# Memory attention with the two heads of a couple in opposite row halves

## What was changed

Two heads of a couple now share 128 rows: in the segment that is worked on, one head's rows lie in the lower half and the other's in the upper half. The reads are split in 64-column stationary tiles for queries and for keys; the updates become 64-row tiles that alternate between the row halves; scores and weighing lose their masked blocks and are done in 64x64 blocks. The softmax of a pair is masked, lowered by its maxima and divided by its sums on VectorE for all four heads at once, with one exponential on ScalarE between. The deltas, the mix and the memory's share of the output take fewer and wider instructions. Weighing moves to after the next pair's first read, and the output projection has a PSUM region of its own. The projection of values is split by head of a couple, and ScalarE copies it in three pieces. Cut to its core:

```diff
@@ TensorE @@
                 if kind == "v":
-                    at = slice(half * P, (half + 1) * P)
-                    for k in range(KD):
-                        for i, (x, w) in enumerate(((keyed_hi, w_h), (keyed_hi, w_l), (keyed_lo, w_h))):
-                            last = pe.matmul(bank, x[b][:, k, at], w[:, k, :], start=(k == 0 and i == 0),
-                                             stop=(k == KD - 1 and i == 2))
+                    for a in range(2):
+                        at = slice((1 - a) * SEG, (1 - a) * SEG + P)
+                        out = bank[:, a * HALF:(a + 1) * HALF]
...
-                for hh in range(G):
-                    mm = pe.matmul(scores_ps[:, hh, :], q_t[b][:, hh, p, :], k_t[b][:, hh, p, :], start=True, stop=True)
+                for i in range(COUPLES):
+                    for seg in (EVEN, ODD):
+                        for a in range(2):
+                            at = (2 * i + BLOCK[seg][a]) * SEG
+                            mm = pe.matmul(scores_ps[HALF_ROWS[a], at:at + SEG], q_t[b][:, i, a, p, seg, :], k_t[b][:, i, a, p, seg, :],
+                                           start=True, stop=True)
...
-                for h in range(G):
-                    last = pe.matmul(read_ps[:, h // 2, (h % 2) * (DH + 1):(h % 2 + 1) * (DH + 1)],
-                                     sigma[x.b][:, h, x.p, SIGMA_OF[seg]], memory[:, h, :], start=True, stop=True)
+                for i in range(COUPLES):
+                    for a in range(2):
+                        pe.matmul(read_of(query_read(BLOCK[seg][a], i))[HALF_ROWS[a], :], sigma_q[x.b][:, i, a, x.p, seg, :],
+                                  memory[:, a, i, :], start=True, stop=True)
+                for i in range(COUPLES):
+                    for rows in range(2):
+                        a = HOME[seg][rows]
+                        last = pe.matmul(read_of(key_read(i))[HALF_ROWS[rows], :], sigma_kt[x.b][:, i, x.p, PLACE[a][seg], :],
+                                         memory[:, a, i, :], start=True, stop=True)
...
-                for h in range(G):
-                    last = pe.matmul(update_ps[:, h, :], sigma_k[rows, h, :], neg_delta[rows, h, :], start=True, stop=True)
+                for i in range(COUPLES):
+                    for half, rows in enumerate(HALF_ROWS):
+                        last = pe.matmul(update_ps[:, half, i, :], sigma_k[rows, seg, i, :], neg_delta[rows, i, :], start=True, stop=True)
...
+            def attend(n, h, b, p):
+                for i in range(COUPLES):
+                    for a in range(2):
+                        for home, rows in enumerate(HALF_ROWS):
+                            seg = HOME[a][home]
+                            mm = pe.matmul(out_ps[HALF_ROWS[a], home, i, :], probs_t[rows, i, a, :], v_rest[b][rows, p, seg, i, :],
+                                           start=True, stop=True)
...
+                if not x.first:
+                    attend_wait(x.n - 1, *x.before)
                 retrieve(x, EVEN)
+                if not x.first:
+                    attend(x.n - 1, *x.before)
                 next_unit(0)
+                update(x.n, EVEN)
...
-                for hh in range(G):
-                    mm = pe.transpose(turn_ps[:, hh, :], probs[:, hh, :], core.ident[:])
+                for i in range(COUPLES):
+                    mm = pe.transpose(turn_ps[:, i, :], probs[:, i, :, :].rearrange("p b c -> p (b c)"), core.ident[:])
...
-                for hh in range(G):
-                    head = slice(hh * DH, (hh + 1) * DH)
-                    mm = pe.matmul(out_ps[:, head], probs_t[:, hh, :], v_rest[x.b][:, x.p, head], start=True, stop=True)
@@ ScalarE @@
-                for hh in range(G):
-                    e = act.activation(probs[:, hh, :], probs[:, hh, :], ACT.Exp, bias=neg_max[:, hh:hh + 1],
-                                       accum_out=row_sum[:, hh:hh + 1])
-                retrieval(x.n, EVEN)
+                lowered.wait(act, x.n)
+                act.activation(probs[:], probs[:], ACT.Exp, scale=DH ** -0.5).then_inc(exps_ready.sem, 1)
...
-                retrieval(x.n, ODD)
                 probs_turned.wait(act, x.n)
...
+                read_memory(x.n)
@@ VectorE, one pair @@
+                lower(x.n)
+                retrieval(x, EVEN)
                 if not x.first:
                     mix(x.n - 1)
                 next_weights(0)
-                retrieval(x, EVEN)
+                update(x, EVEN)
                 next_weights(1)
-                update(x, EVEN)
+                normalise(x.n)
                 if not x.first:
                     att_part(x.n - 1, (x.slot - 1) % 4)
                 next_unit(0)
                 next_weights(2)
                 retrieval(x, ODD)
                 next_unit(1)
-                probs_ready.wait(dve, x.n)
-                dve.reciprocal(inv_sum[:], row_sum[:]).then_inc(inv_sum_ready.sem, 1)
+                update(x, ODD)
                 if x.has_next_pair:
                     score_max(x.n + 1)
-                update(x, ODD)
+            def normalise(n):
+                flat = probs[:].rearrange("p i b c -> p (i b) c")
+                exps_ready.wait(dve, n)
+                dve.reduce_sum(row_sum[:], flat, AX_X).then_inc(sum_ready.sem, 1)
+                sum_ready.wait(dve, n)
+                dve.reciprocal(inv_sum[:], row_sum[:]).then_inc(inv_sum_ready.sem, 1)
+                inv_sum_ready.wait(dve, n)
+                dve.tensor_tensor(flat, flat, inv_sum[:].unsqueeze(2).to_broadcast([P, G, SEG]),
+                                  ALU.mult).then_inc(probs_ready.sem, 1)
```

More of the change, by code:

```diff
@@ L325, in phase_memory_attention @@
         W = G * DH
+        COUPLES = G // 2
         raw = first_weights.tiles
@@ L330, in phase_memory_attention @@
         beta_heads = m.sb("beta_heads", [HEADS, 2, DH])
[L331 to L338, removed]
@@ L348, in phase_memory_attention @@
[L348 to L352, removed]
+        beta, beta_rest = m.sb("beta", [P, COUPLES, DH]), m.sb("beta_rest", [P, 2, COUPLES, DH])
+        mask = m.sb("mask", [P, SEG])
+        TRIPLE = 3 * SEG
+        keyed_hi = [m.sb(f"keyed_hi{b}", [P, KD, 2, TRIPLE], F32R) for b in range(2)]
@@ new lines, in phase_memory_attention @@
+        keyed_lo = [m.sb(f"keyed_lo{b}", [P, KD, 2, TRIPLE], F32R) for b in range(2)]
+        q_t = [m.sb(f"q_t{b}", [P, COUPLES, 2, 2, 2, SEG]) for b in range(2)]
+        k_t = [m.sb(f"k_t{b}", [P, COUPLES, 2, 2, 2, SEG]) for b in range(2)]
+        sigma = [m.sb(f"sigma{b}", [P, 2, COUPLES, 2, 4, SEG]) for b in range(2)]
+        sigma_q = [s[:, 0].rearrange("p i a (t s) c -> p i a t s c", t=2) for s in sigma]
+        sigma_kt = [s[:, 1] for s in sigma]
+        v = [m.sb(f"v{b}", [P, 2, 2, COUPLES, DH]) for b in range(2)]
@@ new lines, in phase_memory_attention @@
+        v_rest = [m.sb(f"v_rest{b}", [P, 2, 2, COUPLES, DH]) for b in range(2)]
+        z_step = [m.sb(f"z_step{b}", [P, COUPLES, 2, 4]) for b in range(2)]
+        exp_min = m.sb("exp_min", [P, 2, W])
+        memory = m.sb("memory", [P, 2, COUPLES, DH + 1])
+        probs = m.sb("probs", [P, COUPLES, 2, SEG])
+        row_max, row_sum, inv_sum = (m.sb(n, [P, G]) for n in ("row_max", "row_sum", "inv_sum"))
+        probs_t = m.sb("probs_t", [P, COUPLES, 2, SEG])
+        sigma_k = m.sb("sigma_k", [P, 2, COUPLES, DH])
@@ L353, in phase_memory_attention @@
+        inv_den = m.sb("inv_den", [P, 2, 3])
+        neg_delta = m.sb("neg_delta", [P, COUPLES, DH])
+        from_memory, weighted_memory, att = (m.sb(n, [P, 2, COUPLES, DH]) for n in ("from_memory", "weighted_memory", "att"))
         att_hi, att_lo = m.sb("att_hi", [P, HEADS, P], F32R), m.sb("att_lo", [P, HEADS, P], F32R)
@@ L496, in key_order @@
                 s = src[:, :, cols(c, HALF)].rearrange("p k (t s c) -> p k t s c", t=2, s=2)
[L497 removed]
+                d = dst[:].rearrange("p k t (s c) -> p k t s c", s=3)
                 for k in range(KD):
[L499 to L500 removed]
+                    for to in range(3):
+                        last = pool.tensor_copy(d[:, k, :, to, :], s[:, k, :, (to + 1) % 2, :].bitcast(F32))
                 if part == 1:
@@ L591, in turn_sigma @@
                 if p == 0:
-                    keys_copied.wait(pe, h)
+                    sigma_ready.wait(pe, h)
                 probs_t_ready.wait_before(pe, n)
-                for hh in range(G):
-                    mm = pe.transpose(turn_ps[:, hh, :], sigma_kt[b][:, hh, p, :], core.ident[:])
+                for seg in (EVEN, ODD):
+                    for i in range(COUPLES):
+                        keys = sigma_kt[b][:, i, p, 2 * seg:2 * seg + 2, :].rearrange("p a c -> p (a c)")
+                        mm = pe.transpose(turn_ps[:, seg * COUPLES + i, :], keys, core.ident[:])
                 mm.then_inc(sigma_turned.sem, 1)
@@ L621, in turn_att @@
                 att_ready.wait(pe, n)
-                for h in range(G):
```

(92 more changed lines are left out.)

196 lines of the change are left out of this document (104 added, 92 removed).

## The computation

```python
x = x + _layernorm(_L0_attn_ref(_layernorm(x, axis=-1), ...), axis=-1)

def step(carry, seg):                    # one segment of SEG = 64 rows, per head
    mem, z = carry
    qq, kk, vv = seg
    sigma_q = jax.nn.elu(qq) + 1.0
    scores = jnp.einsum('bhsk,bhtk->bhst', qq, kk) / scale
    scores = jnp.where(causal_mask, scores, -jnp.inf)
    att_dot = jax.nn.softmax(scores, axis=-1) @ vv
    att_mem = sigma_q @ mem / (sigma_q @ z)
    sigma_k = jax.nn.elu(kk) + 1.0
    delta = vv - sigma_k @ mem / (sigma_k @ z)
    mem_new = mem + jnp.einsum('bhsk,bhsv->bhkv', sigma_k, delta)
    z_new = z + sigma_k.sum(axis=-2, keepdims=True).transpose(0, 1, 3, 2)
    att = beta * att_mem + (1.0 - beta) * att_dot
    out = att.reshape(Bsz, SEG, H * DV) @ Wo
    return ((mem_new, z_new), out)
```

## The kernel as it stood

| what | value |
| --- | --- |
| time, median of 3 | 1918.83 us (1916.08 to 1939.04) |
| profiled execution | 1921.18 us, its span 1919.5 us |
| TensorE matmul / weight load busy | 1670.0 us (87%) / 1294.4 us (67%) |
| VectorE / ScalarE / GpSimd busy | 1205.9 (63%) / 1133.6 (59%) / 496.6 us (26%) |
| first to last read of the probabilities' scores | 61.8 to 919.7 us |

### Profiler output for the unedited kernel

One profiled execution on the slowest core, in us unless ns is written; L12 is line 12 of the kernel. 1 busy time (PEld: TensorE's weight loads), 2 busy tenths in 40 slices (PEclk: granted clock), 3 DMA queues, 4 the chain that ended last, 5 costly groups with the idle time before them and its releaser, 6 DMA issues. The chain is left out here.

```text
span 1919.5 us, 37228 instructions
## 1 busy us (share of the span) xinstructions
PE 1670.0 (87%) x12688; PEld 1294.4 (67%) x12688; DVE 1205.9 (63%) x3197; ACT 1133.6 (59%) x2700; POOL 496.6 (26%) x814
## 2 busy tenths in 40 slices
PE   2899999999999999999589993588998999968887
PEld 2899988998989989899467782343343333327776
DVE  5777777777767877777445533576677888423442
ACT  3776777667667777777254431055576778854332
POOL 1222222222222222222153322132225111133322
PEclk9999999999999999999789996567698999988998
DMA  4000001000100000000221224922020000000000
GB/s 133 34 4 3 3 13 38 4 3 10 42 5 2 2 13 6 4 3 3 87 67 34 87 75 135 158 71 35 2 35 2 2 2 2 2 9 1 12 12 23
DMA packets 40836, 56.55 MB, mean 29 GB/s; under 512 B 5024, under 2 KB 26944, under 8 KB 40384
## 3 DMA queue, kind: packets, MB, share of 16 engines
q1 hardware_dynamic: 36416, 44.87, 8.0%
q10 hardware_dynamic: 4256, 9.57, 2.9%
HBM read 37.37 MB, written 16.79 MB: 28 GB/s over the span
## 5 line engine op out<-in xcount | busy, mean ns | idle before, releaser
L1816 DVE TENSOR_REDUCE att_maxima<-att_rows_ps 128x2 f32<-128x1024 f32 (+3 forms) x320 | 335.2, 1064 | 103.4 <-PE att_rows_ps L1707 51.5
L1807 ACT ACTIVATE att_probs<-att_keyed_ps 128x512 f32<-128x512 f32 (+3 forms) x640 | 306.7, 532 | 118.7 <-PE att_keyed_ps L1728 105.2
L534 POOL TENSOR_TENSOR mem_weighted_memory<-mem_from_memory,mem_beta 128x512 f32<-128x512 f32 x64 | 81.5, 1273 | 585.9 <-ACT mem_from_memory L731 585.9
L1747 PE MATMUL att_out_ps<-att_probs,values_v_ones 128*32 128x256 f32 (+1 forms) x2304 | 195.2, 414 | 4.3 <-ACT att_out_t L1795 3.6
L1707 PE MATMUL att_rows_ps<-stacks_k,stacks_q 48*128 48x512 f32 (+3 forms) x640 | 141.9, 439 | 43.4 <-DMA stacks_q<-q_parts 21.0
L1728 PE MATMUL att_keyed_ps<-stacks_q,stacks_k 50*128 50x512 f32 (+3 forms) x640 | 161.8, 502 | 16.7 <-ACT att_probs L1807 13.3
L731 ACT ACTIVATE mem_from_memory<-mem_read_ps,mem_inv_den 64x128 f32<-64x128 f32 x512 | 144.1, 356 | 42.6 <-DVE mem_inv_den L830 39.6
L1728 PEld LDWEIGHTS att_keyed_ps<-stacks_q,stacks_k 50*128 50x128 f32 x640 | 64.6, 199 | 153.8 <-ACT att_probs L1807 137.7
L606 PE MATMUL mem_read_ps<-mem_memory,mem_sigma 128*128 128x129 f32 x1024 | 141.5, 280 | 21.9 <-DVE mem_memory L851 16.6
L616 PE MATMUL mem_update_ps<-mem_neg_delta,mem_sigma_k 64*128 64x128 f32 x1024 | 148.3, 285 | 2.4 <-DVE mem_neg_delta L835 2.3
L835 DVE SCALAR_TENSOR_TENSOR mem_neg_delta<-mem_read_ps,mem_inv_den,mem_v 64x128 f32<-64x128 f32 x512 | 146.5, 348 | 5.6 <-DVE mem_inv_den L830 1.0
(11 more groups left out here) (280 smaller groups left out, 4421.9 us busy)
## 6 DMA issues: line engine op xcount, KB each, us to landing
q_parts<-front_parts SPq DMA_DIRECT2D x24, 256.0 KB
k_parts<-front_parts SPq DMA_DIRECT2D x24, 256.0 KB
stacks_k<-k_parts ACTq DMA_DIRECT2D x6, 768.0 KB, 37.2
stacks_q<-q_parts SPq DMA_DIRECT2D x4, 768.0 KB, 10.5
in_x<-L_attn_x SPq DMA_DIRECT2D x4, 512.0 KB, 5.5
raw_k<-L_attn_Wk SPq DMA_DIRECT2D x4, 512.0 KB, 5.0
raw_q<-L_attn_Wq SPq DMA_DIRECT2D x4, 512.0 KB, 5.7
raw_v<-L_attn_Wv SPq DMA_DIRECT2D x4, 512.0 KB, 6.4
```

The source lines that it names most:

```text
L1747: last = pe.matmul(out_ps[2 * HD * i:2 * HD * (i + 1), low:high], v_ones.weights(kb, side * PAIRS1 + 2 * g + hp), probs[:, s % 3, hp, side ...
L1807: act.activation(probs[:, s % 3, i // SIDES, i % SIDES, off:CHUNK], keyed_ps[:, (G * s + i) % 3, off:CHUNK], ACT.Exp, scale=HD ** -0.5).th ...
L1816: dve.reduce_max(maxima[:, :, hp, r, kc], rows_ps[:, place_of["rows", 2 * t + hp] % 2, :, 0:width], AX_X).then_inc(rows_read, 1)
```

## Timing with the edit

Change in run time: -4.1%.

The changed kernel took 1850.34 us in the median of 4 runs (1848.87 to 1881.5), where the kernel before, timed beside it, took 1926.84 us (1916.08 to 1939.04): a ratio of 0.9593, with a 95% interval of 0.9521 to 0.9664, so faster by more than 2%. On a second chip it took 1862.7 us against 1912.94, a ratio of 0.975 (0.9673 to 0.9827): faster too, but whether by more than 2% stays open.

The account below looks back on a forecast made before the run. TensorE was taken to bound the memory attention. Savings of 2.2 us a pair, 141 us, less 45 us of waits, left 96 us, less a few for longer copies of the values: 1826 us, range 1765 to 1900.

Parts of the forecast that it names:

- TensorE as the limit: Memory attention: TensorE bounds it, busy for 834.49 of 868.00 us, against 632.74 on VectorE and 612.19 on ScalarE.
- Tiles in halves overlap: Memory attention: tiles in different array halves run at once; updates save about 1.0 us a pair, scores and weighing 0.5 each.
- The reads stay level: Reads of the memory: twice as many, at unchanged cost; without overlap they would add 2.0 us a pair.
- the sum: Memory attention on TensorE: savings of updates, scores, weighing and two dropped transposes, 2.2 us a pair, 141 us in all.
- 0.7 us a pair, 45 us, of new waits: TensorE waits for VectorE's line before the ODD delta, at the probabilities' turn and values' unit; 45 us off the gain.
- The rival, shorter VectorE and ScalarE work: Memory's chain: fewer, wider VectorE and ScalarE instructions bring the gain; posed with the experiments, 1865 us or less, no chance given.

## Looking back

### Why the prediction was right in direction and range, and too high in its gain

Forecast were 1826 us, within 1765 to 1900, a gain of 93 us on 1918.83; measured were 1850.34 us, a ratio of 0.9593 (0.9521 to 0.9664) to the kernel before. By the medians of that comparison the gain is 77 us (1926.84 to 1850.34), on a second chip 50 us (1912.94 to 1862.7). In the memory attention itself, from the first to the last read of the memory (the stage), it is 56 us, from 866.0 to 810.0. So the time came within 24 us of the forecast in part by luck: some 20 us of the first comparison's gain lie outside the stage, where hardly anything was changed.

**The main cause.** The memory attention is bound by TensorE, and TensorE's stream got shorter because matmuls in different row or column halves of its array run at the same time. With nothing changed but the four update matmuls of a segment, put all into one row half, their eight records went from 0.65 us back to 1.08, the stage from 810.0 to 862.3 us (866.0 before the change; up to 12 of these 52 us by a lower granted clock, 58 by the updates' own groups, less some waits), and the kernel to a ratio of 1.0056 (1.0002 to 1.011) with the kernel before. With the same matmuls merely in another order inside their groups, the gain went as well (863.9 us in the stage, ratio 0.9998), while the other engines did the same work.

**TensorE as the limit: right.** It was busy for 834.49 of 868.00 us before and is busy for 757.42 of 797.00 us now, and both runs above changed nothing but its stream.

**Tiles in halves overlap: right, a little less than assumed.** The prediction took this from the later attention, whose column tiles of 32 overlap. It put the updates at 1.0 us saved a pair, scores and weighing at 0.5 each, two dropped transposes at 0.2. Measured from start to start, where no wait stands between: 0.86 for the updates (twice 1.08 to 0.65), 0.47 for the scores (0.99 to 0.52), 0.3 for the weighing (0.89 to 0.60), 0.2 for the transposes. That is 1.8 us a pair against 2.2. The Trainium skill's page "TensorEngine Tiling (Array Packing)", section "Tiling Modes", says that tiles work independently and can load weights and multiply in parallel, and its section on the theoretical speedup gives up to 2 times where one dimension is at most 64. By the rows the updates got 1.08 / 0.65 = 1.7 times faster, so the trace agrees with the first, and with the second as a bound.

**"The reads stay level": the first step that failed.** Twice as many 64-column reads were taken to cost as much as before, since two run at once. They cost 1.04 us a segment against 0.89, 0.30 us a pair or 19 us in all.

**The groups that the sum left out: the second.** The ledger of the stage counts each record of TensorE from its start to the start of the next one, so a wait stands with the group ahead of it:

| group of matmuls | forecast saving, us | before, us | after, us | measured saving, us |
| --- | --- | --- | --- | --- |
| updates | 64 | 141.0 | 82.5 | 58.5 |
| weighing | 32 | 84.4 | 51.2 | 33.2 |
| scores | 32 | 62.7 | 53.5 | 9.2 |
| transposes of the probabilities | 13 | 28.0 | 15.6 | 12.4 |
| transposes of att | 0 | 36.3 | 31.9 | 4.4 |
| reads | 0 | 119.1 | 134.9 | -15.8 |
| projection units of k | 0 | 96.1 | 119.3 | -23.2 |
| projection units of q and v | 0 | 182.4 | 198.0 | -15.6 |
| transposes of sigma | 0 | 31.1 | 37.1 | -6.0 |
| output projection | 0 | 84.9 | 86.4 | -1.5 |

Saved are 118 us and lost 62, which leaves the 56. The units of q and v and the transposes of sigma, 22 us dearer, had no place in the sum. In a pair TensorE now goes 9 times from one tile shape to another (128x128, 128x64, 64x128, 64x64), where it went 4 times, and at each of these places the gap to the next group's first record is 0.20 to 0.21 us where nothing waits, against mostly 0.11 to 0.12 between full tiles. Five more at 0.09 us are 29 us in the stage. With scores and transposes dealt out in turn, six more changes a pair cost at least 0.12 us each, which would make it 38. These changes were not taken out one by one; they lie in the rows of the reads, of k, q and v, and of sigma. The Trainium skill's page "TensorEngine Tiling (Array Packing)", section "Key Properties", states that a change of tiling mode, unlike a change of tile, drains TensorE. The wider gaps, and the 1.99 us against 1.11 for transposes and scores dealt out in turn, agree with it.

**0.7 us a pair, 45 us, of new waits: in the wrong place, and too many.** The prediction said that TensorE would wait for VectorE at the transposes of the probabilities and at the values' unit. It hardly does: 0.6 us at the first and 2.4 us at the second in the whole stage, and VectorE came down to 8.9 us a pair. TensorE waits ahead of a pair's first (EVEN) read and ahead of its EVEN update. Beyond the shortest gap at each place, the wait ahead of the EVEN read went from 28 to 21 us; it stood behind the weighing and now stands behind the scores, which is why the scores' row shows only 9 us. Ahead of the EVEN update it went from 2 to 14, inside the row of k. With some 7 us more where a group of heads changes, waits grew by about 12 us and not 45. The profile's own list shows less at these two places, since it counts only what lies behind a matmul's modelled end. Which wait holds the EVEN read stays open: the profile names no engine for most of it.

**The rival, shorter VectorE and ScalarE work: worth less, and not the cause.** The kernel before, with its deltas, its shares of the memory and its mix cut to the changed kernel's size, was 1.0% faster (ratio 0.9898, 0.984 to 0.996), 28 us in the stage, 21 of them in the wait ahead of the EVEN read. In the changed kernel this work was as short in the runs that lost the gain.

### What to carry to other kernels

Where TensorE is full and its matmuls use 64 rows or 64 columns, lay the operands so that independent ones fall into opposite halves: the updates went from 1.08 to 0.65 us for the same matmuls. Count the changes of tile shape that this brings, and group matmuls by shape: here one change cost 0.09 us by the single gaps and 0.12 or more in the reordered transposes and scores, and halves that were split for the reads paid nothing (0.89 to 1.04 us). Check the overlap in the trace by records of two halves that start at the same moment, and a group's price from its start to the next group's start, not by busy time, which reads 95 or 96% either way.

### What the runs showed of the hardware that was not expected

Matmuls of different halves did not start in program order: with the reads reordered to all of the lower half first, records of the upper half started beside records of the lower half that stood before them (L629 at 412.33 beside L633 at 412.33, 412.44 and on), four records ahead of their place. That fits what the orders cost, though it was not tested by itself: updates, with four records a half, overlapped as well in either order (0.65 us), and groups of eight a half did so only in part (reads, 1.53 against 1.04 us) or, for the scores, hardly (0.92 against 0.52 us).

A VectorE operation with both inputs in SBUF was held up while GpSimd ran a multiplication: the subtraction of the maxima took 1.13 us in the median beside it, 0.475 when moved away from it, and 0.42 at best. The masking just ahead of it, of the same size but with one input in PSUM, took 0.42 us beside such a multiplication too. The Trainium skill's page "SBUF — State Buffer", section "SBUF: two separate sides", says that the two engines share a pair of ports as an exclusive lock. The trace agrees: a subtraction that started at 406.56 us beside a multiplication of 406.24 to 407.51 ended at 407.79, shortly after it.

The later attention, which no kernel here touched, ran in very different times at different granted clocks. Its main stretch, by the busy times in windows, in a profile of the reordered kernel, the changed kernel's second and its first:

```profile
1257.00:1684.00 427.00, 394.64 (x3920) 163.28 (x3924) 310.94 (x330) 319.33 (x669) 104.90 (x277) 0.93 0.07 14
```

```profile
1196.00:1638.00 442.00, 412.36 (x3932) 169.65 (x3932) 311.65 (x330) 319.65 (x670) 105.17 (x278) 0.89 0.07 15
```

```profile
1198.00:1663.00 465.00, 437.51 (x3920) 177.42 (x3924) 310.85 (x331) 320.75 (x669) 104.90 (x277) 0.83 0.07 15
```

The same work takes 427, 442 and 465 us at a mean granted clock of 0.93, 0.89 and 0.83 (the third column from the right), each a mean of stretches at 2.4 and at 1.2 GHz. Between the two profiles of the changed kernel this stretch makes 23 of the 25 us by which the whole times differ (1856.16 and 1881.5). That is most of the scatter of whole times, and the reason why the stage tells the effect of a change in the memory attention better than the kernel's time does.
